# A scan kernel on one core: TensorE subtracts the channel mean, and three small operations leave VectorE

## The chip, the cores and the metric

The kernel runs on 1 core of one Trainium2 chip. The metric is the time of one execution in microseconds of the device; lower is better. Three runs of the kernel before took 17888.45, 17902.42 and 17912.59 us, the median is 17902.42 us. A fourth execution was profiled.

## The reference, cut to what matters

The input x has 4 images of 256 channels and 128 x 128 points, in f32. Two layers are added to it, each on a group norm of what stands there: x = x + conv(gn(x)), and then x = x + mamba(gn(x)). The change touches the second layer alone. It treats the 16384 points of an image as a sequence of tokens:

```
x_norm = layernorm(x_flat, g_norm, b_norm)          # over the 256 channels of a token
xs     = four chunks of 64 channels, each a sequence of its own
xz     = xs @ W_in.T;  xc, z = halves of 128
xc     = silu(causal conv of 4 taps over time + b_conv)
dt     = softplus(x_dbl[:RK] @ W_dt.T + b_dt);  Bm, Cm: 16 states each
h      = exp(dt * A) * h + dt * Bm * xc             # a scan over time, for 128 channels x 16 states
y      = (sum over states of h * Cm + xc * D_par) * silu(z)
ym     = y @ W_outp.T
yn     = layernorm(ym, g_norm1, b_norm1)            # over 64 channels: the second norm
yn     = gelu(yn @ W_fc1.T + b_fc1) @ W_fc2.T + b_fc2
ym     = yn + skip_scale * xs                       # the mixing sum
out    = silu(batch-norm scale and shift of (ym @ W_out))
```

## The kernel before, in words

Three stages follow each other. The first reads x for its statistics, the second computes the convolution layer and stores its result x1 in HBM, the third is the second layer. The change touches only the third (and its constants).

The third stage works in units of 512 tokens, 128 of them (4 images of 32). The 256 channels are two tiles of 128 partitions (j = 0, 1). A unit has two halves j, and each half 32 scans: two chunks c of 64 channels, 16 states n each. So a unit is 64 steps q = 0 to 63 on VectorE, and each step is one multiplication (`drive_q`, line 1103: the B row times dt*x into PSUM, issued one step ahead) and one scan (`scan_q`, line 1112). Beside that, for each step, ScalarE makes the decay exp(dt*A) (line 640), issued six steps ahead, GpSimd multiplies the scan's result by the C row (`product`, line 423), and TensorE sums the products into PSUM with an identity matrix (`total`, line 848), four steps behind. Scans, decays and products have rings of eight buffers.

B and C rows lie in HBM, and the SP queue loads them broadcast over the partitions, two steps at a time, into rings of eight (`load_bc`, line 297). Loads of B and C alternate in one queue: the B load of steps q, q+1 waits until multiplication q-7 is done, and the C load of q, q+1 until product q-7 is done. SP also issues in that order, at the place of a given step, the load of the next unit's x1 (step 0), the shifts of xn for the causal convolution (steps 28 and 40), the stores of B and C (22 and 54) and the store of the result (step 48, behind the loads of 48).

All else of a unit is put between these steps by an order written out by hand: the constants at the top (`F_...`, `B_...`, `U_...`) name the slot s = 0 to 31 of a half at which every engine issues an operation in its own list. `F_` is the front path of the next half (projections, convolution, silu, dt), `B_` the back path of the last half (output projection, second norm, the two layers of the MLP, mixing), `U_` the norm and the result of a unit. An engine works its list in order and waits on semaphores.

Steps that the change touches, as they were: ScalarE applies the group norm to the loaded x1 (`norm_hat`); TensorE forms the mean over 256 channels (`norm_mean`, two matmuls with 1/256, into PSUM bank `V_BANK`); VectorE subtracts it (`norm_centre`, line 1065, slot 5); ScalarE squares (`norm_sq`, line 523); TensorE forms the variance; ScalarE makes rstd; VectorE multiplies by g_norm and rstd (`norm_scale`, line 1072, slots 12 and 30); ScalarE adds the bias (`norm_out`) and makes the skip path xk. In the back path ScalarE writes the second norm's rstd into PSUM, VectorE multiplies (`y_norm`, line 1083, slot 19), TensorE runs the MLP, and VectorE adds xk to its result (`mix_in`, line 1089, slot 28). VectorE also forms dt*x once for every 16 steps (`dt_x`, line 1079, in front of multiplications 0, 16, 32 and 48) and the gate product (`y_gate`, line 1120, slots 5 and 21). dt is made by ScalarE (abs, exp, log) and by GpSimd in three pairs of sums (`relu_plus_e`, `dt_rest`, `dt_sum`, lines 429, 437, 443). The residual x1 is loaded by SP into `xres` and added by GpSimd (`result`, line 449).

## Time and profile before

| what | us |
|---|---|
| median of three runs | 17902.42 |
| the profiled execution | 17908.17 |
| its span, first to last instruction | 17906.5 |
| VectorE busy | 17362.2 (97%) |
| TensorE matmul busy | 14739.6 (82%) |
| GpSimd busy | 13332.3 (74%) |
| ScalarE busy | 12098.0 (68%) |

The names in the rows: PE is TensorE's matmul, PEld its weight load, DVE VectorE, ACT ScalarE, POOL GpSimd, SP SyncE; L1103 is line 1103. Tiles cut from one large buffer all stand as `arena` (B and C rows, decays, scans, products), PSUM as `PS`. One f32 matmul of the program stands as two records of TensorE. Busy time doesn't count the waiting of an engine; where an instruction waited, the rows show idle time in front of it and who released it.

### The profile page before, as it was taken

The page shows a single profiled execution, that of the slowest core. Times are in us where ns is not written, and L with a number is a line of the kernel's source. Part 1 is how long each engine was busy: PE and PEld are TensorE (multiplying, and loading weights), DVE is VectorE, ACT ScalarE, POOL GpSimd, SP SyncE. Part 2 cuts the span into 40 slices and gives each one's busy share as a digit, 9 for nine tenths or more (in the row PEclk, how much of TensorE's full clock was granted, in tenths as well). Part 3 has the DMA queues.
Part 4 walks back from the last instruction along what each step waited for, and adds up shares of the span by engine and source line. Part 5 has one row for each costly group of instructions (what it writes and reads, how often), then busy time and mean ns, then how long its engine had stood idle before and what let it go on. Part 6 is the DMA issues. An engine that isn't in the chain of part 4 may idle for free.

```text
span 17906.5 us, 195737 instructions
## 1 busy us (share of the span) xinstructions
PE 14739.6 (82%) x32306; PEld 5493.1 (31%) x32306; DVE 17362.2 (97%) x19618; ACT 12098.0 (68%) x16084; POOL 13332.3 (74%) x14289
## 2 busy tenths in 40 slices
PE   1777888888888888888888888888888888888888
PEld 0332333333333333333333333333333333333332
DVE  8888999999999999999999999999999999999999
ACT  0112777777777777777777777777777777777776
POOL 0002888888888888888888888888888888888887
PEclk9898999999999999999999999999999999999998
DMA  4234888888888888888888888888888888888887
GB/s 172 111 112 147 285 284 285 283 285 288 282 286 283 283 283 282 285 283 287 283 286 282 289 282 286 282 281 283 283 283 283 284 281 287 284 287 279 287 280 264
DMA packets 1353746, 4807.93 MB, mean 269 GB/s; under 512 B 157016, under 2 KB 157536, under 8 KB 1337312
## 3 DMA queue, kind: packets, MB, share of 16 engines
q1 hardware_dynamic: 1336288, 4740.33, 77.5%
q0 software_dynamic: 17408, 67.11, 1.0%
q14 instruction: 40, 0.33, 0.0%
q8 instruction: 10, 0.16, 0.0%
HBM read 4571.69 MB, written 167.77 MB: 265 GB/s over the span
## 4 chain that ended last, share of the span: by engine, by line
DVE 32%; issue 29%; POOL 15%; ACT 10%; PE 9%; DMA 2%; DVEq 2%; SPq 0%; POOLq 0%; ACTq 0%
DVE arena L1112 17%; POOL arena L423 11%; PE PS L848 5%; DVE arena L1041 4%; DVE PS L1103 4%; ACT arena L640 3%; POOL rlu L429 2%; DMA arena<-bc_scratch 2%; PE PS L845 2%; DVE PS L1079 1%; ACT wlog L587 1%; POOL init L417 1%; ACT vab L585 1%; DVE xl L1065 1%; DVE bnst L915 1%
## 5 line engine op out<-in xcount | busy, mean ns | idle before, releaser
L423 POOL TENSOR_TENSOR arena<-arena 128x512 f32<-128x512 f32 x8192 | 10537.7, 1294 | 1028.1 <-DVE arena L1112 899.0
L1112 DVE TENSOR_TENSOR_SCAN arena<-arena,init,PS 128x512 f32<-128x512 f32 x8192 | 10423.3, 1272 | 2.9 <-ACT arena L640 0.5
L848 PE MATMUL PS<-arena,ident 128*128 128x512 f32 x16384 | 8431.8, 646 | 564.9 <-POOL arena L423 564.7
L640 ACT ACTIVATE arena<-dt,aneg 128x512 f32<-128x512 f32 x8192 | 5468.8, 712 | 1212.9 <-DVE arena L1112 1185.4
L1103 DVE TENSOR_TENSOR PS<-arena,PS 128x512 f32<-128x512 f32 x8192 | 5559.2, 679 | 178.5 <-DVE PS L1079 105.4
L848 PEld LDWEIGHTS PS<-arena,ident 128*128 128x128 f32 x16384 | 3203.9, 205 | 5659.9 <-issue 3590.6
L417 POOL TENSOR_TENSOR init<-arena,keepc 128x2 f32<-128x2 f32 x4096 | 844.6, 206 | 1255.4 <-DVE arena L1112 1253.4
L845 PE MATMUL PS<-xc,dgd 128*128 128x512 f32 x1024 | 849.4, 924 | 901.9 <-DVE yz L1120 901.9
L815 PE MATMUL PS<-yn,wfc 64*128 64x512 f32 x1536 | 806.7, 927 | 611.1 <-DVE yn L1083 611.1
L396 POOL DMA_DIRECT2D x_scratch<-arena x64 | 48.4, 756 | 1578.0 <-DVEq L1045 1543.8
L613 ACT ACTIVATE arena<-PS,cols 128x512 f32<-128x512 f32 x512 | 323.7, 683 | 1311.0 <-PE PS L822 1311.0
L733 PE MATMUL PS<-arena,dgw 128*128 128x512 f32 x2048 | 940.6, 620 | 314.1 <-DVE dgw L1027 170.0
L429 POOL TENSOR_TENSOR rlu<-rlu,vab 128x512 f32<-128x512 f32 x512 | 649.8, 1269 | 652.5 <-ACT vab L577 652.5
L774 PE MATMUL PS<-xn,wconv 128*128 128x512 f32 x2048 | 991.9, 606 | 162.9 <-ACT vab L556 162.9
L1041 DVE SCALAR_TENSOR_TENSOR arena<-arena,w 128x2048 f32<-128x2048 f32 x320 | 752.6, 2352 | 29.2 <-DVE arena L1034 16.6
L505 ACT ACTIVATE arena<-arena,coef 128x2304 f32<-128x2304 f32 (+1 forms) x64 | 145.9, 2280 | 854.7 <-DVEq L1044 854.3
L585 ACT ACTIVATE vab<-wlog 128x1024 f32<-128x1024 f32 x256 | 270.6, 1057 | 649.5 <-POOL rlu L429 649.5
L733 PEld LDWEIGHTS PS<-arena,dgw 128*128 128x128 f32 x2048 | 399.9, 198 | 854.1 <-issue 670.0
L845 PEld LDWEIGHTS PS<-xc,dgd 128*128 128x128 f32 x1024 | 205.2, 250 | 1471.9 <-DVE yz L1120 1471.4
L437 POOL TENSOR_TENSOR rlu<-rlu,wlog 128x512 f32<-128x512 f32 x512 | 650.4, 1270 | 2.4 <-ACT wlog L587 2.4
L443 POOL TENSOR_TENSOR dt<-vab,rlu 128x512 f32<-128x512 f32 x512 | 651.0, 1272 | 0.0
L774 PEld LDWEIGHTS PS<-xn,wconv 128*128 128x128 f32 x2048 | 378.2, 193 | 745.7 <-issue 723.5
(154 smaller groups left out, 13552.9 us busy)
## 6 DMA issues: line engine op xcount, KB each, us to landing
arena<-bc_scratch SPq DMA_DIRECT2D x8192, 512.0 KB, 4.9
xn<-xn SPq DMA_DIRECT2D x512, 128.5 KB, 4.3
arena<-in_x SPq DMA_DIRECT2D x64, 1024.0 KB, 4.5
x_scratch<-arena POOLq DMA_DIRECT2D x64, 1024.0 KB, 4.6
xl<-x_scratch SPq DMA_DIRECT2D x128, 512.0 KB, 7.8
arena<-x_scratch SPq DMA_DIRECT2D x128, 512.0 KB, 5.5
out_y<-fin SPq DMA_DIRECT2D x128, 512.0 KB, 5.9
arena<-in_x SPq DMA_DIRECT2D x48, 1152.0 KB, 4.9
```

The costliest lines, as they stand in the source:

```text
L417: pool.tensor_tensor(init[:, q - 1:q + 1], hst[:, r - 1:r + 1, T - 1:T].rearrange("p r a -> p (r a)"), keepc[:, :].to_broadcast([P, 2]), A ...
L423: pool.tensor_tensor(prod[:, r, :], hst[:, r, :], crep[:, q % RING, :], ALU.mult).then_inc(q_prod, 1)
L429: pool.tensor_tensor(rlu[:, t], rlu[:, t], vab[:, t], ALU.add).then_inc(p_x1, 1)
L640: act.activation(decay[:, q % DEEP, :], dt[:, j, c * T:(c + 1) * T], ACT.Exp, scale=aneg[:, n:n + 1]).then_inc(q_exp, 1)
L733: ins = pe.matmul(PS[:, 4 * (k % 2) + rb, :].rearrange("p (r c) -> p r c", c=WW), dgw[:, j, i, :], xh[k % 2][:, 4 * rb + dy:4 * rb + dy + ...
L774: ins = pe.matmul(W[c], wconv[:, c, k, :], xn[:, j, c, 2 * k + 1:2 * k + 1 + T], start=(k == 0), stop=(k == 1))
L815: ins = pe.matmul(dst, wfc1[c * DM:(c + 1) * DM, h * P:(h + 1) * P], yn[c * DM:(c + 1) * DM, :], start=True, stop=True)
L845: pe.matmul(PS[:, Y_BANK, :], dgd[:, :], xc[:, j, c * T:(c + 1) * T], start=True, stop=False, skip_group_check=True)
L848: pe.matmul(PS[:, Y_BANK, :], ident[:, :], prod[:, q % DEEP, :], start=False, stop=(n == NS - 1), skip_group_check=True).then_inc(q_sum, 1)
L1041: link_b(dve.scalar_tensor_tensor(out=acc, in0=xh[k % 2][:, dy:dy + PR, dx:dx + WW], scalar=w9[:, bass.ds(w0 + tap, 1)], in1=acc, op0=ALU. ...
L1103: dve.tensor_tensor(PS[:, drive_bank(q), :], brep[:, q % RING, :], PS[:, DU_BANK, :], ALU.mult).then_inc(q_drv, 1)
L1112: dve.tensor_tensor_scan(hst[:, q % DEEP, :], decay[:, q % DEEP, :], PS[:, drive_bank(q), :], init[:, q:q + 1], ALU.mult, ALU.add).then_in ...
```

## The change: what it does

TensorE centres x: for each half j, two matmuls with `centre` = I - 1/256 on the half's own tile and `other` = -1/256 on the other tile put x minus its mean into `V_BANK`. ScalarE copies that to SBUF (`xcen`) and squares it from PSUM, half by half, so that the halves follow each other through the one bank. GpSimd multiplies by rstd alone (slots 11 and 30); g_norm becomes the scale of ScalarE's `norm_out` and, times the skip scale, of `skip_path`. The second norm's rstd goes to SBUF (`yrs`), and GpSimd does the product, at slot 15. TensorE adds xk to the MLP's result with an identity, in PSUM, and ScalarE copies it out (`mix_out`). The residual is no longer loaded and added: GpSimd issues a DMA that adds x1 from HBM onto the result in SBUF, and SP's store waits for its landing. Slots are moved, and VectorE's loop head gets a fixed place among the instructions.

```
-F_Z, F_ZC, F_CONV, F_SILU, F_BC, F_BCC, F_DT, F_ABS, F_E, F_LN = 0, 1, 2, 7, 8, 9, 10, 11, 12, 13
-F_X1, F_X2, F_DTS = 12, 15, 18
-B_YZ, B_OUTP, B_YMC, B_YVAR, B_YRSTD, B_YN = LAG + 1, 9, 10, 11, 13, 19
-B_FC1, B_GELU, B_FC1L, B_FC2, B_XI, B_XK = 20, 22, 23, 26, 28, 29
-U_HAT, U_MEAN, U_CEN, U_SQ, U_VAR, U_RSTD, U_XG, U_XN = 3, 4, 5, 6, 7, 8, 12, 14
-U_XG1, U_WOUT, U_FIN, U_RES = 30, 29, 31, 1
+F_Z, F_ZC, F_CONV, F_SILU, F_BC, F_BCC, F_DT, F_ABS, F_E, F_LN = 0, 1, 2, 7, 8, 9, 10, 11, 12, 14
+F_X1, F_X2, F_DTS = 13, 17, 19
+B_YZ, B_OUTP, B_YMC, B_YVAR, B_YRSTD, B_YN = LAG + 1, 9, 10, 11, 13, 15
+B_FC1, B_GELU, B_FC1L, B_FC2, B_XI, B_XK = 18, 20, 21, 24, 26, 29
+U_HAT, U_MEAN, U_SQ, U_VAR, U_RSTD, U_XG, U_XN, U_XN1 = 2, (3, 5), (4, 6), 7, 8, (11, 30), 13, 31
+U_WOUT, U_FIN, U_RES = 29, 31, 3
...
-            def load_res(u):
-                sp.wait_ge(u_res, u + 1)
-                sp.dma_start(xres.rearrange("p (a j t) -> p a j t", a=1, j=NJ),
-                             x1s[bass.ds(u, 1)].rearrange("u p j t -> p u j t")).then_inc(u_xr, 16)
-
             def store_out(b, t, u):
-                sp.wait_ge(u_res, u + 2)
+                sp.wait_ge(u_res, u * 16 + 16)
...
             def result(u):
                 pool.wait_ge(u_fin, u + 1)
-                pool.wait_ge(u_xr, (u + 1) * 16)
-                for j in range(NJ):
-                    ins = pool.tensor_tensor(fin[:, j, :], xres[:, j * T:(j + 1) * T], fin[:, j, :], ALU.add)
-                ins.then_inc(u_res, 1)
+                pool.dma_start(fin[:, :, :].rearrange("p (a j) t -> p a j t", a=1),
+                               x1s[bass.ds(u, 1)].rearrange("u p j t -> p u j t"), accum_op=ALU.add).then_inc(u_res, 16)
+
+            def y_norm(u, j):
+                pool.wait_ge(p_yrs, 2 * u + j + 1)
+                pool.tensor_tensor(yn[:, :], yn[:, :], yrs[:, :], ALU.mult).then_inc(p_yn, 1)
+
+            def norm_scale(u, j):
+                pool.wait_ge(u_rstd, u + 1)
+                wait(pool, p_xk, 2 * (u - 1) + j + 1)
+                pool.tensor_tensor(xhat[:, j, :], xcen[:, j * T:(j + 1) * T], rstd[:, :], ALU.mult).then_inc(u_xg, 1)
...
-            def norm_sq(u):
-                act.wait_ge(u_cen, u + 1)
-                wait(act, p_x2, 4 * u - 2)
-                act.activation(wlog[:, :], xl[:, :], ACT.Square).then_inc(u_sq, 1)
+            def norm_sq(u, j):
+                act.wait_ge(u_cen, 2 * u + j + 1)
+                if j == 0:
+                    wait(act, p_x2, 4 * u - 2)
+                    wait(act, u_xg, NJ * u)
+                act.activation(xcen[:, j * T:(j + 1) * T], PS[:, V_BANK, :], ACT.Copy)
+                act.activation(wlog[:, j * T:(j + 1) * T], PS[:, V_BANK, :], ACT.Square).then_inc(u_sq, 1)
...
+            def mix_out(u, j):
+                act.wait_ge(p_f2, 2 * u + j + 1)
+                act.activation(xi[:, j, :], PS[:, V_BANK, :], ACT.Copy).then_inc(p_xi, 1)
...
-            def norm_mean(u):
-                pe.wait_ge(u_hat, u + 1)
-                wait(pe, p_xi, 2 * u - 3)
-                pe.matmul(V, mean256[:, :], xl[:, 0:T], start=True, stop=False)
-                pe.matmul(V, mean256[:, :], xl[:, T:2 * T], start=False, stop=True).then_inc(u_mean, 1)
+            def norm_centre(u, j):
+                if j == 0:
+                    pe.wait_ge(u_hat, u + 1)
+                    wait(pe, p_xi, 2 * u - 3)
+                else:
+                    pe.wait_ge(u_sq, 2 * u + 1)
+                for i in range(NJ):
+                    ins = pe.matmul(V, (centre if i == j else other)[:, :], xl[:, i * T:(i + 1) * T],
+                                    start=(i == 0), stop=(i == NJ - 1))
+                ins.then_inc(u_cen, 1)
...
             def fc2(u, j):
+                pe.wait_ge(p_xk, 2 * u + j + 1)
                 pe.wait_ge(p_gel, 2 * u + j + 1)
                 for h in range(2):
                     for c in range(2):
-                        ins = pe.matmul(PS[c * DM:(c + 1) * DM, V_BANK, :], wfc2[:, h, :], gel[h][:, c * T:(c + 1) * T],
-                                        start=(h == 0), stop=(h == 1))
+                        pe.matmul(PS[c * DM:(c + 1) * DM, V_BANK, :], wfc2[:, h, :], gel[h][:, c * T:(c + 1) * T],
+                                  start=(h == 0), stop=False)
+                for c in range(2):
+                    rows = slice(c * DM, (c + 1) * DM)
+                    ins = pe.matmul(PS[rows, V_BANK, :], ident[rows, rows], xk[rows, j, :], start=False, stop=True)
                 ins.then_inc(p_f2, 1)
...
-            def norm_centre(u):
-                dve.wait_ge(u_mean, u + 1)
-                for j in range(NJ):
-                    ins = dve.tensor_tensor(xl[:, j * T:(j + 1) * T], xl[:, j * T:(j + 1) * T], PS[:, V_BANK, :],
-                                            ALU.subtract)
-                ins.then_inc(u_cen, 1)
-
-            def norm_scale(u, j):
-                dve.wait_ge(u_rstd, u + 1)
-                wait(dve, p_xk, 2 * (u - 1) + j + 1)
-                dve.scalar_tensor_tensor(out=xhat[:, j, :], in0=xl[:, j * T:(j + 1) * T], scalar=c_gn[:, j:j + 1],
-                                         in1=rstd[:, :], op0=ALU.mult, op1=ALU.mult).then_inc(u_xg, 1)
...
-            def y_norm(u, j):
-                dve.wait_ge(p_yrs, 2 * u + j + 1)
-                dve.tensor_tensor(yn[:, :], yn[:, :], PS[:, V_BANK, :], ALU.mult).then_inc(p_yn, 1)
-
-            def mix_in(u, j):
-                s = 2 * u + j
-                dve.wait_ge(p_f2, s + 1)
-                dve.wait_ge(p_xk, s + 1)
-                dve.tensor_tensor(xi[:, j, :], PS[:, V_BANK, :], xk[:, j, :], ALU.add).then_inc(p_xi, 1)
...
-            with dve.Fori(1, NU - 1) as u:
+            with nc.Fori(1, NU - 1, engines=bass.OrderedEngineSet([mybir.EngineType.DVE]),
+                         head_slot={mybir.EngineType.DVE: 0}) as u:
                 emit(u)
```

## Rows read from the trace of the kernel before

**Rows 1.** The page: busy us of each engine, share of the span, instructions.
```profile
PE 14739.6 (82%) x32306; PEld 5493.1 (31%) x32306; DVE 17362.2 (97%) x19618; ACT 12098.0 (68%) x16084; POOL 13332.3 (74%) x14289
```

**Rows 2.** Two stretches: start:end, length, engines' busy us, granted clock, DMA share, GB/s.
```profile
0.00:1685.50 1685.50, 971.98 (x2130) 417.10 (x2130) 1399.90 (x1193) 176.95 (x114) 59.26 (x88) 0.91 0.35 128
1685.50:17906.50 16221.00, 13767.66 (x30176) 5076.01 (x30176) 15962.25 (x18426) 11921.02 (x15971) 13273.06 (x14201) 0.92 0.83 283
```

**Rows 3.** VectorE's groups: count, busy us, mean ns, idle us before, and who ended it.
```profile
L1103 DVE TENSOR_TENSOR PS<-arena,PS 128x512 f32<-128x512 f32 x8192 | 5559.2, 679 | 178.5 <-DVE PS L1079 105.4 <-DMA arena<-bc_scratch 63.8
L1079 DVE TENSOR_TENSOR PS<-dt,xc 128x512 f32<-128x512 f32 x512 | 480.6, 939 | 26.9 <-POOL dt L443 26.9
...
L1072 DVE SCALAR_TENSOR_TENSOR xhat<-xl,cols,rstd 128x512 f32<-128x512 f32 x256 | 186.2, 728 | 5.7 <-ACT rstd L529 5.7
L1089 DVE TENSOR_TENSOR xi<-PS,xk 128x512 f32<-128x512 f32 x256 | 172.7, 675 | 57.1 <-PE PS L828 56.8
L1083 DVE TENSOR_TENSOR yn<-yn,PS 128x512 f32<-128x512 f32 x256 | 169.8, 663 | 4.8 <-ACT PS L605 4.8
L1065 DVE TENSOR_TENSOR xl<-xl,PS 128x512 f32<-128x512 f32 x256 | 163.3, 680 | 10.7 <-PE PS L749 10.7
```

**Rows 4.** VectorE's timeline in one unit: start us, duration us, instruction, idle time before.
```profile
8048.61 0.67 DVE L1120 TENSOR_TENSOR yz<-PS,sz 128x512 f32<-128x512 f32 x1
...
8058.06 0.68 DVE L1103 TENSOR_TENSOR PS<-arena,PS 128x512 f32<-128x512 f32 x1
8058.64 1.27 DVE L1112 TENSOR_TENSOR_SCAN arena<-arena,init,PS 128x512 f32<-128x512 f32 x1
8059.83 0.68 DVE L1103 TENSOR_TENSOR PS<-arena,PS 128x512 f32<-128x512 f32 x1
...
8061.60 0.67 DVE L1089 TENSOR_TENSOR xi<-PS,xk 128x512 f32<-128x512 f32 x1
8062.71 0.70 DVE L1103 TENSOR_TENSOR PS<-arena,PS 128x512 f32<-128x512 f32 x1 [0.44 <-DMA arena<-bc_scratch]
...
8066.27 0.73 DVE L1072 SCALAR_TENSOR_TENSOR xhat<-xl,cols,rstd 128x512 f32<-128x512 f32 x1
8066.92 1.77 DVE L1079 TENSOR_TENSOR PS<-dt,xc 128x512 f32<-128x512 f32 x1
```

**Rows 5.** GpSimd's timeline in the same unit; x2 is two instructions in one row.
```profile
8036.61 1.27 POOL L429 TENSOR_TENSOR rlu<-rlu,vab 128x512 f32<-128x512 f32 x1 [4.46 <-ACT vab L577]
...
8054.49 2.53 POOL L423 TENSOR_TENSOR arena<-arena 128x512 f32<-128x512 f32 x2
...
8057.09 2.54 POOL L423 TENSOR_TENSOR arena<-arena 128x512 f32<-128x512 f32 x2
...
8066.44 1.69 POOL L423 TENSOR_TENSOR arena<-arena 128x512 f32<-128x512 f32 x1 [0.20 <-DVE arena L1112]
```

**Rows 6.** The SP queue's timeline in the same unit: issues of DMAs.
```profile
8055.83 0.32 SPq L297 DMA_DIRECT2D arena<-bc_scratch  x1
8056.25 1.12 SPq L322 DMA_DIRECT2D xn<-xn  x2
8057.48 1.28 SPq L297 DMA_DIRECT2D arena<-bc_scratch  x2
```

**Rows 7.** Groups of the other engines, columns as in rows 3.
```profile
L449 POOL TENSOR_TENSOR fin<-arena,fin 128x512 f32<-128x512 f32 x256 | 320.1, 1273 | 22.7 <-ACT fin L628 22.7
...
L597 ACT ACTIVATE yn<-PS 128x512 f32<-128x512 f32 x256 | 152.4, 595 | 185.2 <-PE PS L799 185.2
...
L523 ACT ACTIVATE wlog<-xl 128x1024 f32<-128x1024 f32 x128 | 135.3, 1057 | 374.7 <-DVE xl L1065 374.7
...
L748 PE MATMUL PS<-xl,mean 128*128 128x512 f32 x256 | 131.7, 597 | 7.9 <-ACT xl L515 7.9
```

**Rows 8.** DMA issues of the page: queue, count, KB each, median us to landing.
```profile
x_scratch<-arena POOLq DMA_DIRECT2D x64, 1024.0 KB, 4.6
xl<-x_scratch SPq DMA_DIRECT2D x128, 512.0 KB, 7.8
```

More of the change, by code:

```diff
@@ L165, in build @@
         c_kb = sb("c_kb", [P, NJ])
+        c_kg = sb("c_kg", [P, NJ])
+        yrs = sb("yrs", [P, T])
+        xcen = sb("xcen", [P, 2 * T])
+        centre = sb("centre", [P, P])
+        other = sb("other", [P, P])
         xk = sb("xk", [P, NJ, T])
@@ L656, in emit @@
                         if exists(bu):
-                            for step, at in ((y_copy, B_YMC), (y_rstd, B_YRSTD), (gelus, B_GELU)):
+                            for step, at in ((y_copy, B_YMC), (y_rstd, B_YRSTD), (gelus, B_GELU), (mix_out, B_XI)):
                                 if s == at:
@@ L873, in emit @@
                         if j == 0:
-                            if s == U_MEAN and exists(u + 1):
-                                norm_mean(u + 1)
+                            for i in range(NJ):
+                                if s == U_MEAN[i] and exists(u + 1):
+                                    norm_centre(u + 1, i)
                             if s == U_VAR and exists(u + 1):
```

55 lines of the change are left out of this document (26 added, 29 removed).

## The prediction, written before the changed kernel was timed

> **What bounds the kernel now.** I read the busy shares first: VectorE is busy 17362 of 17906.5 us, TensorE 82%, GpSimd 74%, ScalarE 68% [rows 1]. The stretches then show where: up to 1685.5 us nothing of this change runs, and after it 128 units take 16221 us, of which VectorE is busy 15962, or 98% [rows 2]. A unit costs 126.7 us with filling and draining. VectorE's groups say what it does there [rows 3], and its timeline gives what an instruction really takes: a multiplication (0.68) and its scan (1.27) follow each other every 1.77 us (8058.06 to 8059.83), so each instruction's step is some 0.09 us shorter than its printed duration [rows 4]. So an instruction taken from VectorE's list is worth its step, as long as nothing that it waits for comes late. That second half decides this case, so I looked for what VectorE already waits for. It is little, and one item is telling: 63.8 us for the B rows, or 0.50 us a unit [rows 3], seen as 0.44 us in front of multiplication 30 [rows 4].
>
> **Removed from VectorE.** Per unit, by the means of [rows 3] less 0.09 each: two subtractions of the mean at 680 ns, 2 x 0.59 = 1.18; two second-norm products at 663, 2 x 0.57 = 1.15; two mixing sums at 675, 2 x 0.59 = 1.17; two scalings, 2 x 0.65 (8066.27 to 8066.92 [rows 4]) = 1.30. Sum 4.80 us. With them go their own waits, 57.1 + 10.7 + 5.7 + 4.8 = 78.3 us in all, 0.61 us a unit [rows 3].
>
> **The stall between VectorE and GpSimd.** The multiplication of dt by x would take some 675 ns by the other VectorE products of its shape [rows 3], but takes 1.77 us where it follows a scaling (8066.92) [rows 4], and GpSimd's product beside it takes 1.69 instead of 1.27 us [rows 5]. Both VectorE instructions read two operands from SBUF. The mean of dt by x is 939 ns over four a unit [rows 3], so this costs 4 x 0.265 = 1.06 us a unit. The scalings go, but GpSimd gets more to do and is more often in the middle of something when the four remaining ones come. I leave 1.06 as it is: between 0 and 4 x 1.1 = 4.4 us if each met the worst case, nearest to the row's own mean.
> The Trainium skill (SBUF — State Buffer, Who interferes with whom) says that a VectorE instruction with two SBUF inputs and a GpSimd instruction that reads SBUF exclude each other for a whole instruction, whichever came first. The trace agrees (1.77 us). It speaks against moving work to GpSimd: with the stall growing as GpSimd's share, 0.88 for 0.82, the sum would be 0.08 us a unit worse.
>
> **Added on GpSimd.** Two scalings and two products at 1273 ns (the price of the residual sum, also three streams of 512) come, two residual sums go, and an accumulating DMA is issued, for which I allow as much as one of these instructions [rows 7]: 3 x 1.27 = 3.8 us on 13273 / 128 = 103.7 us a unit [rows 2]: 107.5 us, under the 122 that come out below. As a whole it doesn't bound. Its position does.
> The SP queue sends C rows only when GpSimd has freed their place, and B rows stand behind them. In the unit shown, GpSimd's idle time ends at 8036.61 with the first dt sum after product 12; six side sums and products 13 to 21 follow, product 21 ends at 8055.76 (first half of 8054.49) [rows 5], C load 28 goes at 8055.83, two shifts of xn at 8056.25, B load 30 at 8057.48 [rows 6], and VectorE starts multiplication 30 at 8062.71, 0.44 late [rows 4]. From product 21 to multiplication 30 is therefore 6.95 us, whatever VectorE does.
> After the change the stretch begins after product 11, holds eight side instructions (scaling, dt sums two by two, the second-norm product) and products 12 to 21: 8 x 1.22 + 10 x 1.30 (8054.49 to 8057.09 is two) = 22.8 us. Product 11 ends 2.06 us before the end of product 12 (8036.61 - 4.46 = 8032.15) [rows 5], at 8030.1, less the 1.18 us of subtractions ahead of it: 8028.9. Without any wait product 21 would end at 8051.7. But the dt sums wait for ScalarE's exponential, which now ends at 8036.5, and which GpSimd would want 1.2 + 2.6 us after 8028.9, at 8032.7. ScalarE comes earlier by its wait for VectorE's subtraction, 374.7 / 128 = 2.9 us; it does more there: four half-width passes at 0.6 us for one of 1.06, +1.3 us [rows 7]. Net 1.6 us earlier, and up to 2.9 if the first half hides in its idle time. I take 2.2: exponential at 8034.3, a wait of 1.6 us, product 21 at 8053.3, multiplication 30 not before 8060.3. VectorE alone would be there at 8062.71 - 0.44 less what is removed ahead of it (1.18 + 0.65 + 0.58 + 0.59 = 3.0): 8059.3. The wait is 1.0 us here, and 1.4 with the longer landings of other units (the same queue takes up to 7.8 us for 512 KB [rows 8]). Against 0.5 now I charge +0.9 us a unit; 0 if the exponential comes in time, +2.7 if it comes no earlier than now.
>
> **Added on TensorE and ScalarE.** Two more logical matmuls for centring, each two records at 597 ns [rows 7] that follow each other closer than that, and two 64-row ones a half in the mixing: some 4 us a unit, at most 8. TensorE's 13768 / 128 = 107.6 us [rows 2] become 112 to 116 of 122; its records are pipelined, so this leaves room. It sets the end only if VectorE's gate product (last total of a half) has to wait for it: now the first layer of the MLP is issued behind that total, afterwards ahead of it, and waits for GpSimd's second-norm product. By the times above that product is the eighth instruction of the stretch (four of 1.22, four of 1.30) and ends at 8028.9 + 1.6 + 10.1 = 8040.6. The gate product of slot 21 stood at 8048.61 [rows 4] and comes 2.4 us earlier, at 8046.2; 5.6 us remain for three logical matmuls and a total, eight records of 0.6, 4.8 us even one after the other. I charge nothing; without that room it would be 1 to 2 us a unit. ScalarE gets 1.3 us and two copies at 0.6: 11921 / 128 = 93.1 [rows 2] and 2.5 of 122; it issues its decays six steps ahead (6 x 1.77 = 10.6 us), so nothing.
>
> **The residual by accumulating DMA.** The load of x1 leaves the SP queue, a gain for its neighbours of at most the 0.5 us already counted. The store, which stands in SP's queue ahead of B load 50, now waits for a landing. From GpSimd's slot 35, where it is issued, to multiplication 50 are 14 steps of 1.77, 25 us; B load 50 takes up to 7.8 and the issues 1. A landing of up to 16 us is hidden. The same bytes take 7.8 us as a load in this stage, and 1 MB from GpSimd's queue took 4.6 us in the quiet stage [rows 8]; an accumulation isn't in the trace. Charge 0; beyond 16 us each us is one us a unit.
> The Trainium skill (DMA: Bandwidth & Descriptors, Anatomy of one DMA — SWDGE path) gives about 2.0 us plus the bytes at 436 GB/s, 4.4 us for 1 MB, and the 4.6 agree; 512 KB would be an estimate of 3.2 us, for plain copies.
> VectorE's loop head gets a fixed place; none of its groups shows idle time laid to the loop [rows 3], so 0.
>
> **Sum.** -4.80 - 0.61 + 0.9 = -4.51 us a unit; 128 units: -577 us. The profiled execution took 17908.2 us (span 17906.5), 5.8 more than the median of the runs shown: 17331 us.
>
> **Rivals.**
> A, the late load takes the gain of the first half of each unit: the exponential comes no earlier, because ScalarE and TensorE now hand the mean back and forth twice through one PSUM bank. For it: four passes where there was one, and a place where VectorE waits already. Against it: the 2.9 us wait on VectorE that goes. +2.7 instead of +0.9: 1.8 x 128 = 230 us: 17561, and with a gate wait of 1 us 17689.
> B, slower than before: the accumulating DMA lands late and the store holds the SP queue, with the B and C loads behind it. It decides from 16 us; at 16 + 4.5 = 20.5 us all is lost, at 25 us the unit is 4.5 us longer than now: 18484. For it: it reads both operands among loads that keep the DMA engines 83% busy [rows 2]; twice 7.8 is just 16. Against it: 7.8 for the plain load.
> C, the change does more: no late load, no stall on the shared port: -4.80 - 0.61 - 1.06 - 0.50 = -6.97 us, 17016.
>
> **How the numbers follow.** Forecast (17150 to 17480) 0.58, A 0.22, C and its neighbourhood below 17150 0.07, B and other losses 0.10, no change 0.03. Range for 8 in 10: 17120 to 17660, from two thirds of the way to C up to nearly A with its gate wait. Faster by over 0.2% (what this measurement tells from none) 0.87, within 0.2% 0.03, slower 0.10.
>
> **What would show it.** The four groups gone from VectorE, its share of the span still above 96%: the forecast. An idle time in front of the multiplication, released by the DMA of B rows, of 100 to 250 us in all: the +0.9; over 350: A. The dt-x product's mean near 0.94: the port term; above 1.3 the term was too small. Idle time of SP's store released by the accumulating DMA and a landing over 16 us: B. Wrong altogether if the gate product or the scan gets idle time of hundreds of us: then the second norm's way over GpSimd is late, which I counted as hidden.

## The result, and the profile after

The changed kernel takes 17492.15 us (median of four runs, 17484.07 to 17498.98); the kernel before, run beside it, takes 17905.42 us (17888.45 to 17912.59). The ratio is 0.977, with an interval of 0.9753 to 0.9787. That is faster by 413 us. The time lies 161 us above the 17331 forecast, inside the range of 17120 to 17660, and 12 us beyond the band of 17150 to 17480 that had the chance of 0.58.

The page of the profile after, busy time by engine, answers to [rows 1]:

```profile
PE 15152.8 (87%) x33842; PEld 5676.7 (32%) x33842; DVE 16748.0 (96%) x18597; ACT 12367.2 (71%) x16724; POOL 13684.8 (78%) x14673
```

The two stretches, cut where VectorE's first scan starts, with the columns of [rows 2]:

```profile
0.00:1695.90 1695.90, 973.23 (x2134) 418.49 (x2134) 1398.13 (x1192) 178.44 (x117) 61.76 (x90) 0.91 0.35 127
1695.90:17496.00 15800.10, 14179.60 (x31708) 5258.23 (x31708) 15349.85 (x17406) 12188.75 (x16608) 13623.03 (x14583) 0.90 0.87 291
```

The third stage shrank from 16221.0 to 15800.1 us, by 3.29 us a unit. The two halves of that number tell different things. VectorE's busy time in the stage fell by 15962.25 - 15349.85 = 612.4 us, or 4.78 us a unit; the sum had 4.80. Its idle time in the stage rose from 258.75 to 450.25 us, by 191.5; the sum had +0.29 us a unit, 37 us. So the instructions were priced right and the waits were not. VectorE's groups say which waits, columns as in [rows 3]:

```profile
L1114 DVE TENSOR_TENSOR PS<-arena,PS 128x512 f32<-128x512 f32 x8192 | 5547.0, 677 | 294.1 <-DMA arena<-bc_scratch 177.4 <-DVE PS L1100 106.3 <-issue 1.4
...
L1100 DVE TENSOR_TENSOR PS<-dt,xc 128x512 f32<-128x512 f32 x512 | 481.5, 940 | 44.9 <-POOL dt L439 44.9
L1131 DVE TENSOR_TENSOR yz<-PS,sz 128x512 f32<-128x512 f32 x512 | 344.1, 672 | 122.9 <-PE PS L877 122.9
```

The gate product's group in the kernel before:

```profile
L1120 DVE TENSOR_TENSOR yz<-PS,sz 128x512 f32<-128x512 f32 x512 | 341.4, 667 | 2.8 <-PE PS L848 2.8
```

VectorE's waits, one row for each instruction and what it waited for: us in total, times, longest us.

```profile
DVE PS L1114 <- DMA arena<-bc_scratch: 177.4, 127, 3.3
...
DVE yz L1131 <- PE PS L877: 122.9, 127, 3.3
...
DVE PS L1100 <- POOL dt L439: 44.9, 1, 44.9
```

The wait for the B rows went from 63.8 to 177.4 us, 1.39 us a unit. That is the forecast's own number. The gate product (line 1131 now) had 2.8 us of idle time before and has 122.9, once in nearly every unit; the forecast charged it at nothing. The dt-x product (dt*x, line 1100 now) has a mean of 940 ns after 939, and its one wait of 44.9 us (26.9 before) comes ahead of the first scan, while the pipeline fills.

The balance of the idle time in the third stage: +120.1 for the gate product, +113.6 for the B rows, -63.6 for the four removed groups, +22.3 behind VectorE's last instruction (11.0 us before, 33.3 now, as the last unit's second norm and mixing sum run on other engines), and -0.9 elsewhere. The sum is 191.5. The other 14.7 us of the removed groups' 78.3 stood ahead of the first scan, as that one wait for dt does; the stretch up to there is 10.4 us longer all the same.

### The profile page after: what moved, and what is told of

Its sections match the earlier page's. It is cut to its first block, busy times and chain, and to the rows that moved or that the text cites. A ratio compares the mean times of both kernels' runs of the same rounds, so it can differ in the third digit from the quotient of the medians.

```text
span 17496.0 us, 198937 instructions
## 1 busy us (share of the span) xinstructions
PE 15152.8 (87%) x33842; PEld 5676.7 (32%) x33842; DVE 16748.0 (96%) x18597; ACT 12367.2 (71%) x16724; POOL 13684.8 (78%) x14673
## 4 chain that ended last, share of the span: by engine, by line
PE 26%; DVE 22%; issue 20%; POOL 16%; ACT 14%; DMA 1%; DVEq 1%; POOLq 0%; ACTq 0%; SPq 0%
POOL arena L419 13%; DVE arena L1123 12%; PE PS L877 12%; ACT arena L657 5%; DVE arena L1075 4%; PE PS L799 2%; PE PS L772 2%; PE PS L874 2%; DVE PS L1114 2%; ACT xn L559 1%; PE PS L847 1%; POOL rlu L425 1%; PE PS L854 1%; ACT vab L569 1%; PE PS L807 1%
## 5 line engine op out<-in xcount | busy, mean ns | idle before, releaser
L877 PE MATMUL PS<-arena,ident 128*128 128x512 f32 x16384 | 8231.1, 639 | 3.5 <-POOL arena L419 3.2
L1114 DVE TENSOR_TENSOR PS<-arena,PS 128x512 f32<-128x512 f32 x8192 | 5547.0, 677 | 294.1 <-DMA arena<-bc_scratch 177.4
L413 POOL TENSOR_TENSOR init<-arena,keepc 128x2 f32<-128x2 f32 x4096 | 777.8, 190 | 943.4 <-DVE arena L1123 941.9
L840 PE MATMUL PS<-yn,wfc 64*128 64x512 f32 x1536 | 759.2, 853 | 677.2 <-POOL yn L448 677.2
L632 ACT ACTIVATE xi<-PS 128x512 f32<-128x512 f32 x256 | 152.8, 597 | 1091.6 <-PE PS L858 1091.6
L847 PE MATMUL PS<-yn,wfc 64*128 64x512 f32 x512 | 530.1, 1137 | 453.4 <-ACT arena L623 452.6
L874 PE MATMUL PS<-xc,dgd 128*128 128x512 f32 x1024 | 804.2, 878 | 82.0 <-DVE yz L1131 79.2
L425 POOL TENSOR_TENSOR rlu<-rlu,vab 128x512 f32<-128x512 f32 x512 | 648.6, 1267 | 141.4 <-ACT vab L590 132.1
```

The costliest lines, as they stand in the source:

```text
L413: pool.tensor_tensor(init[:, q - 1:q + 1], hst[:, r - 1:r + 1, T - 1:T].rearrange("p r a -> p (r a)"), keepc[:, :].to_broadcast([P, 2]), A ...
L425: pool.tensor_tensor(rlu[:, t], rlu[:, t], vab[:, t], ALU.add).then_inc(p_x1, 1)
L840: ins = pe.matmul(dst, wfc1[c * DM:(c + 1) * DM, h * P:(h + 1) * P], yn[c * DM:(c + 1) * DM, :], start=True, stop=True)
L874: pe.matmul(PS[:, Y_BANK, :], dgd[:, :], xc[:, j, c * T:(c + 1) * T], start=True, stop=False, skip_group_check=True)
L877: pe.matmul(PS[:, Y_BANK, :], ident[:, :], prod[:, q % DEEP, :], start=False, stop=(n == NS - 1), skip_group_check=True).then_inc(q_sum, 1)
L1114: dve.tensor_tensor(PS[:, drive_bank(q), :], brep[:, q % RING, :], PS[:, DU_BANK, :], ALU.mult).then_inc(q_drv, 1)
```

## Why the gate product waits

The gate product of line 1131 needs the last total of a chunk from TensorE. Early in the second half (slot 37 of the unit's 64) that total stands on TensorE behind half of the next convolution. (Slots of VectorE are counted here by its scans: what stands between scans 30 and 31 is at slot 30.) Of the four gate products of a unit only this one waits in the changed kernel: 119.6 us of the 122.9 are at slot 37, the other 3.3 behind the last scan. TensorE's timeline around it in one unit of the kernel before, in which scan 29 starts at 9328.44 (start us, duration us, instruction, idle time before):

```profile
9336.52 1.54 PE L764 MATMUL PS<-xn,win 64*128 64x512 f32 x4 [3.48 <-ACT fin L628]
...
9341.05 1.88 PE L774 MATMUL PS<-xn,wconv 128*128 128x512 f32 x4
9342.77 1.02 PE L848 MATMUL PS<-arena,ident 128*128 128x512 f32 x2
```

VectorE in the same unit, the scaling, the dt-x product and the gate product:

```profile
9331.40 0.73 DVE L1072 SCALAR_TENSOR_TENSOR xhat<-xl,cols,rstd 128x512 f32<-128x512 f32 x1
9332.05 1.77 DVE L1079 TENSOR_TENSOR PS<-dt,xc 128x512 f32<-128x512 f32 x1
...
9346.43 0.67 DVE L1120 TENSOR_TENSOR yz<-PS,sz 128x512 f32<-128x512 f32 x1
```

The same unit of the kernel after, in which scan 29 starts at 9142.78; TensorE first:

```profile
9153.40 1.13 PE L789 MATMUL PS<-xn,win 64*128 64x512 f32 x4 [1.46 <-ACT fin L645]
...
9156.94 1.98 PE L799 MATMUL PS<-xn,wconv 128*128 128x512 f32 x4 [0.50 <-ACT vab L569]
9158.76 1.02 PE L877 MATMUL PS<-arena,ident 128*128 128x512 f32 x2
```

GpSimd's second scaling, ScalarE's norm output that waits for it, and VectorE's gate product:

```profile
9147.49 1.27 POOL L453 TENSOR_TENSOR xhat<-xcen,rstd 128x512 f32<-128x512 f32 x1
```
```profile
9148.85 1.64 ACT L559 ACTIVATE xn<-xhat,cols 64x512 f32<-64x512 f32 x2 [2.38 <-POOL xhat L453]
```
```profile
9159.81 0.69 DVE L1131 TENSOR_TENSOR yz<-PS,sz 128x512 f32<-128x512 f32 x1 [0.71 <-PE PS L877]
```

TensorE's projection waits for ScalarE's final pass (`fin`). ScalarE works its list in order, and that pass stands behind the norm output, which waits for the scaling.

Count from scan 29 in both. Before, the scaling ended at +3.7, the projection (L764) began at +8.1, the totals ended at +15.4 (9343.79), and VectorE came to the gate at +18.0: 2.6 us to spare. After, the scaling, now behind product 30 on GpSimd, ends at +6.0, the projection begins at +10.6, the totals end at +17.0 (9159.78), and VectorE is there at +16.3. The chain is 1.65 us later and VectorE 1.7 earlier, because its own scaling (0.65) and the stall of the dt-x product behind it (1.77 against 0.68, 1.1) are gone. 2.6 - 1.65 - 1.7 is -0.7, the idle time that the row shows. Half of what turned the room into a wait is the gain itself.

## The experiments

Each kernel is the changed one with the edit shown; ratios are to the kernel before, run beside it.

### The B load one place earlier

```diff
-            def load_bc(u, g):
+            def load_row(u, g, w):
...
+            def load_bc(u, g):
+                nu, ng = (u, g + 1) if g + 1 < 2 * NQ // RGRP else (u + 1, 0)
+                if exists(nu):
+                    load_row(nu, ng, 0)
+                load_row(u, g, 1)
```

> The changed kernel with one edit: SP sends each B load one place earlier, ahead of the C load it stood behind, so that B rows no longer wait for GpSimd's products. Theory 1 (the late B load comes from its place behind the C load, which waits for product 21 at the end of GpSimd's burst): the 177 us that VectorE waits for B rows fall under 30 us. Of the 1.39 us a unit some comes back at the gate product of slot 37, which now waits 123 us in all: if its wait stays as it is, 177 - 30 = about 150 us are gained, 17340 us; if the wait only moves there, 17450. Rival (the loads land late because the DMA engines are 87% busy and a landing takes 5.5 us instead of 4.9): the order doesn't matter, VectorE still waits over 120 us for B rows and the time stays at 17490.

Measured: 17458.39 us, ratio 0.9757 [0.9741, 0.9774]. VectorE's groups of this kernel, the multiplication, the dt-x product and the gate product:

```profile
L1121 DVE TENSOR_TENSOR PS<-arena,PS 128x512 f32<-128x512 f32 x8192 | 5560.0, 679 | 116.6 <-DVE PS L1107 106.3 <-issue 1.3
L1107 DVE TENSOR_TENSOR PS<-dt,xc 128x512 f32<-128x512 f32 x512 | 549.5, 1073 | 47.0 <-POOL dt L446 47.0
...
L1138 DVE TENSOR_TENSOR yz<-PS,sz 128x512 f32<-128x512 f32 x512 | 344.9, 674 | 210.2 <-PE PS L884 210.2
```

The wait for the B rows is gone, 177 us of it, so its place behind the C load was the cause. The kernel gains only 34, by medians; the two intervals overlap. The gate product's idle time rose by 87 us and the dt-x products' busy time by 68 (at slot 30 from 678 to 1171 ns): these two take back 155 of the 177.

### The convolution behind the totals

```diff
-F_Z, F_ZC, F_CONV, F_SILU, F_BC, F_BCC, F_DT, F_ABS, F_E, F_LN = 0, 1, 2, 7, 8, 9, 10, 11, 12, 14
+F_Z, F_ZC, F_CONV, F_SILU, F_BC, F_BCC, F_DT, F_ABS, F_E, F_LN = 0, 1, 4, 7, 8, 9, 10, 11, 12, 14
```

> The changed kernel with one edit: TensorE issues the convolution at slots 4 and 5 instead of 2 and 3, behind the last two totals of the half before. Theory 1 (the gate product of slot 37 waits because its last total stands behind the first convolution, which waits for ScalarE's copy of z, which is late since ScalarE waits for GpSimd's second scaling): VectorE's 123 us of idle time before the gate product fall under 15 us, and the time falls by up to 110 us, to 17380, less what the B load takes back. Rival (TensorE as a whole is late, with 14180 us busy and a clock of 0.90): the total comes no earlier, the idle time stays above 100 us and the time within 30 us of 17490.

Measured: 17301.76 us, ratio 0.9669 [0.9653, 0.9685], the fastest kernel here: its interval lies wholly below that of the changed kernel. The dt-x product and the gate product:

```profile
L1100 DVE TENSOR_TENSOR PS<-dt,xc 128x512 f32<-128x512 f32 x512 | 411.4, 804 | 44.8 <-POOL dt L439 44.8
L1131 DVE TENSOR_TENSOR yz<-PS,sz 128x512 f32<-128x512 f32 x512 | 342.6, 669 | 19.4 <-PE PS L877 19.4
```

TensorE issues the last totals ahead of the convolution, and the gate's idle time falls from 122.9 to 19.4 us (under 15 were expected), of which none is left at slot 37: it was this order that made it wait. The gain is 190 us, more than the 103 of the gate and more than the 110 expected. Another 70 us come from the dt-x product, 940 to 804 ns: the one at slot 46 no longer meets a running GpSimd sum and takes 680 ns instead of 1712, in the mean over 118 units. At slot 62 the mean rises from 675 to 1167.

### Both edits together

> Both edits, the B loads one place earlier and the convolution at slots 4 and 5. Theory 1: both waits go, and with them 177 + 123 = 300 us less some 40 that stay: 17230 us. VectorE's idle time in the third stage is then that of the dt-x products alone. Rival (TensorE or the DMA engines bound the unit by now): it comes out no better than the better of the two single edits.

Measured: 17528.38 us, ratio 0.9798 [0.9781, 0.9814], 227 us slower than the later convolution alone. Neither of the two waits is there (gate 36.5 us, B rows none), and still the theory missed; the rival's time came, but for a reason that it did not name. The dt-x product, group and the longest case of slot 30:

```profile
L1107 DVE TENSOR_TENSOR PS<-dt,xc 128x512 f32<-128x512 f32 x512 | 774.1, 1512 | 46.5 <-POOL dt L446 46.5
```
```profile
9144.48 4.74 DVE L1107 TENSOR_TENSOR PS<-dt,xc 128x512 f32<-128x512 f32 x1
9149.42 0.70 DVE L1121 TENSOR_TENSOR PS<-arena,PS 128x512 f32<-128x512 f32 x1 [0.20 <-DVE PS L1107]
```

GpSimd meanwhile:

```profile
9144.79 0.20 POOL L420 TENSOR_TENSOR init<-arena,keepc 128x2 f32<-128x2 f32 x1
9144.93 2.50 POOL L426 TENSOR_TENSOR arena<-arena 128x512 f32<-128x512 f32 x2
9147.39 1.28 POOL L460 TENSOR_TENSOR xhat<-xcen,rstd 128x512 f32<-128x512 f32 x1
9151.38 0.19 POOL L420 TENSOR_TENSOR init<-arena,keepc 128x2 f32<-128x2 f32 x1 [2.72 <-DVE arena L1130]
```

dt-x is issued while a product of GpSimd runs, and it is still there when two more products and the scaling have come and gone; it ends 0.55 us after the scaling, and then GpSimd idles for 2.72 us because it needs the next scan. Both engines lose. This unit is the extreme one of 118 (units 5 to 122): in 83 dt-x lasted until the running instruction and two more were done, 3.6 us in the mean, and in 34 it came in after the running one, 1.2 us.

The wait for the B rows just ahead (slot 28) had given GpSimd the time to run out of work before dt-x came (slot 30). With the later convolution alone, GpSimd is in the middle of a product or a scaling when that dt-x is issued in 12 of the 118 units, and the mean is 688 ns; here, with the wait taken away, it is in all 118, and the mean is 2940.

### The shifts behind the B load

Made on the kernel with the later convolution; the B load comes earlier by another way.

```diff
-S_LOADX, S_STORE, S_SHIFT = 0, 22, (28, 40)
+S_LOADX, S_STORE, S_SHIFT = 0, 22, (32, 40)
```

> The kernel with the later convolution (17301 us), with the two shifting DMAs of the first half moved on SP's queue from before the B load of multiplication 30 to behind that of 32. They hold the queue for 1.2 us just ahead of the late B load. Theory: the idle time laid to the B rows falls from 178.9 us to below 60, and VectorE gets 0.9 us a unit or more, unless the dt-x product of slot 30 takes it: 17190 us if it doesn't. Rival: it only moves to the exclusive port, as with the earlier B load: the dt-x mean rises from 804 to above 1000 ns, and the time stays within 50 of 17300.

Measured: 17515.42 us, ratio 0.9781 [0.9765, 0.9798]. The multiplication, whose wait for the B rows is down to 3.0 us, and the dt-x product, from VectorE's groups:

```profile
L1114 DVE TENSOR_TENSOR PS<-arena,PS 128x512 f32<-128x512 f32 x8192 | 5531.2, 675 | 120.2 <-DVE PS L1100 106.2 <-DMA arena<-bc_scratch 3.0 <-issue 1.9
L1100 DVE TENSOR_TENSOR PS<-dt,xc 128x512 f32<-128x512 f32 x512 | 784.8, 1533 | 44.9 <-POOL dt L439 44.9
```

The same as with both edits: 176 us of waiting removed, 373 us of stalled dt-x product in their place. The rival named this, but not its size: the time is 214 us above the later convolution's, not within 50. Two different ways of sending the B load earlier end in the same stall, so it is not a matter of how SP's queue is arranged.

### The scaling out of the run

The kernel with both edits, GpSimd's second scaling one slot later:

```diff
-U_HAT, U_MEAN, U_SQ, U_VAR, U_RSTD, U_XG, U_XN, U_XN1 = 2, (3, 5), (4, 6), 7, 8, (11, 30), 13, 31
+U_HAT, U_MEAN, U_SQ, U_VAR, U_RSTD, U_XG, U_XN, U_XN1 = 2, (3, 5), (4, 6), 7, 8, (11, 31), 13, 31
```

> The kernel with both the earlier B load and the later convolution (17528 us), with GpSimd's second scaling one slot later, behind product 31. There the dt-x product of slot 30 lasted 4.74 us in the unit that I looked at, until the end of three GpSimd instructions that followed each other without a gap, two products and this scaling. Theory: VectorE doesn't get the shared port between two GpSimd instructions that follow each other directly, only when GpSimd has nothing left to run; product 31 needs a scan that comes after dt-x, so the scaling leaves the run, which becomes one instruction (1.27 us) shorter: the step of slot 30 falls from 4.91 to about 3.6, the mean of the dt-x product from 1512 to about 1190 ns, and the time by 128 x 1.27 = 163 us to about 17365. Rival: the stall is one instruction's wait and the rest is something else: the dt-x mean stays above 1400 and the time at 17530; if the scaling's delay reaches the gate product, its idle time rises above 150 us.

Measured: 17692.43 us, ratio 0.9882 [0.9866, 0.9899]: a miss. At slot 30 the step from scan to scan did fall from 4.93 to 3.62 us in the mean over 118 units, as expected. But the gate product's idle time rose to 232.2 us, as the last sentence of the expectation feared, and the dt-x product of slot 62 now takes 2888 ns (1120 before this edit) in nearly every unit, so that the mean over all four stays at 1470. The case at slot 30 in one unit, VectorE and then GpSimd:

```profile
9230.33 1.18 DVE L1107 TENSOR_TENSOR PS<-dt,xc 128x512 f32<-128x512 f32 x1
```
```profile
9229.67 2.96 POOL L426 TENSOR_TENSOR arena<-arena 128x512 f32<-128x512 f32 x2
```

Here dt-x does get in between two products that follow each other directly: it ends at 9231.51, and the second product takes 1.73 instead of 1.27 us. Of the 118 units, dt-x came in after the first product in 74, after the second in 42 and after a third instruction in 2. With both edits and the scaling in its old place it came in after the first in 34 and after the third in 83. So the theory that VectorE never gets in between holds only in part; what decides it is left open.

### The scaling earlier, and nothing else

```diff
-U_HAT, U_MEAN, U_SQ, U_VAR, U_RSTD, U_XG, U_XN, U_XN1 = 2, (3, 5), (4, 6), 7, 8, (11, 30), 13, 31
+U_HAT, U_MEAN, U_SQ, U_VAR, U_RSTD, U_XG, U_XN, U_XN1 = 2, (3, 5), (4, 6), 7, 8, (11, 27), 13, 31
```

> GpSimd's second scaling goes three slots earlier, from 30 to 27, and nothing else. Theory: the gate product of slot 37 waits because its total stands on TensorE behind the convolution, which needs ScalarE's norm output, which needs this scaling; three slots are about 5.5 us and the wait has a mean of 0.96 and seldom more than 4, so its 122.9 us of idle time fall below 30, and the time to 17390 us or less; lower still if the stall of slot 46 goes as it did with the later convolution. Rival: another wait sets the convolution (ScalarE's final pass, or the store that it waits for); the gate's idle time stays above 90 us and the time within 30 of 17490.

Measured: 17463.71 us, ratio 0.9755 [0.9739, 0.9771]; the gate's idle time is 56.8 us, between the two. In the unit that answers to the one above, GpSimd and ScalarE:

```profile
9129.40 1.27 POOL L453 TENSOR_TENSOR xhat<-xcen,rstd 128x512 f32<-128x512 f32 x1 [3.55 <-ACT xk L638]
```
```profile
9126.12 0.60 ACT L632 ACTIVATE xi<-PS 128x512 f32<-128x512 f32 x1 [4.40 <-PE PS L858]
...
9134.09 1.28 ACT L645 ACT_TABLE_LOAD   x1 [1.46 <-PE PS L865]
```

The scaling is one link of the chain: moved, it takes half of the gate's wait away. It couldn't come three slots earlier, because it waits 3.55 us for ScalarE's skip path, which stands behind ScalarE's copy of the mixing sum, which waits 4.40 us for TensorE. And once it is early, ScalarE's final pass waits 1.46 us for TensorE's output layer, which needs that mixing sum. In this unit the chain to the convolution has a second strand, through the mixing sum, that ends hardly earlier than the first. The gain is 28 us by medians, with intervals that overlap, and not 66: the dt-x product of slot 30 went from 678 to 1011 ns, 43 us.

### The second norm's product on VectorE again, in two forms

Both leave the product at slot 18 of VectorE's list. First with rstd in SBUF, as the changed kernel has it:

```diff
-                pool.wait_ge(p_yrs, 2 * u + j + 1)
-                pool.tensor_tensor(yn[:, :], yn[:, :], yrs[:, :], ALU.mult).then_inc(p_yn, 1)
+                dve.wait_ge(p_yrs, 2 * u + j + 1)
+                dve.tensor_tensor(yn[:, :], yn[:, :], yrs[:, :], ALU.mult).then_inc(p_yn, 1)
```

> The changed kernel with one part undone: the second norm's product goes back to VectorE, at slot 18, still from SBUF. By VectorE's list alone it costs 2 x 0.58 us a unit, 148 us: 17640 (the reading that each instruction is worth its step). Theory 1 (what the instruction frees on VectorE in the first half is only waited for at the late B load, and GpSimd's burst is 1.22 us shorter without it): in the first half the wait before multiplication 30 falls from 1.4 us to nothing, -1.4 x 128 = -179, and +148 for the steps: 17460 to 17500, no slower than the whole change.

Measured: 17831.13 us, ratio 0.9966 [0.9953, 0.9978]: both expectations missed. The product takes twice its old time, and its second operand now lies in SBUF. To tell that from the place in the list, then with rstd in PSUM, as it was before the change:

```diff
-                act.activation(yrs[:, :], ysq[:, :], ACT.Exp, scale=-0.5).then_inc(p_yrs, 1)
+                act.activation(PS[:, V_BANK, :], ysq[:, :], ACT.Exp, scale=-0.5).then_inc(p_yrs, 1)
...
-                dve.tensor_tensor(yn[:, :], yn[:, :], yrs[:, :], ALU.mult).then_inc(p_yn, 1)
+                dve.tensor_tensor(yn[:, :], yn[:, :], PS[:, V_BANK, :], ALU.mult).then_inc(p_yn, 1)
```

> The second norm's product on VectorE as in the run that put it back there, but its rstd comes from PSUM (as in the kernel before) instead of SBUF. That run took 17831 us, with the product at 1354 ns. Theory of the exclusive port: with one operand in PSUM the product needs 660 to 700 ns, about 0.67 us less twice a unit, 128 x 1.35 = 172 us, so 17660 or a little less. Rival: the 1354 ns came from the place in the list (the product waiting for ScalarE), not from the operand: the mean stays above 1100 ns and the time near 17830.

Measured: 17632.48 us, ratio 0.9852 [0.9836, 0.9869]. The product in the first kernel and in the second:

```profile
L1098 DVE TENSOR_TENSOR yn<-yn,yrs 128x512 f32<-128x512 f32 x256 | 346.5, 1354 | 4.9 <-ACT yrs L612 4.9
```
```profile
L1098 DVE TENSOR_TENSOR yn<-yn,PS 128x512 f32<-128x512 f32 x256 | 169.7, 663 | 4.8 <-ACT PS L612 4.8
```

The same instruction in the same slot takes 1354 ns with both operands in SBUF and 663 with one in PSUM: 0.69 us twice a unit, 177 us, and the two kernels differ by 199. With PSUM the undo costs 140 us against the changed kernel; two steps of 0.57 us a unit, as the sum had them, are 147. The waits shift underneath: the B rows 177.4 to 38.9, the gate 122.9 to 222.9. So the 140 is a sum in which a shorter and a longer wait nearly offset each other; the steps at slots 18 and 50 themselves are 0.59 us longer each.

One thing more shows here. The wait for the B rows has mostly gone, and the dt-x product of slot 30 stays at 676 ns in the mean, with no product or scaling of GpSimd running when it is issued in any of 118 units. GpSimd has one product less to do ahead of it and is done earlier. So the late B load and the stall both come from GpSimd's being late; with less work on it, the one goes without the other in its place.

### The mixing sum on VectorE again, in two slots

```diff
-                        pe.matmul(PS[c * DM:(c + 1) * DM, V_BANK, :], wfc2[:, h, :], gel[h][:, c * T:(c + 1) * T],
-                                  start=(h == 0), stop=False)
...
-                    ins = pe.matmul(PS[rows, V_BANK, :], ident[rows, rows], xk[rows, j, :], start=False, stop=True)
+                        ins = pe.matmul(PS[c * DM:(c + 1) * DM, V_BANK, :], wfc2[:, h, :], gel[h][:, c * T:(c + 1) * T],
+                                        start=(h == 0), stop=(h == 1))
...
-                act.activation(xi[:, j, :], PS[:, V_BANK, :], ACT.Copy).then_inc(p_xi, 1)
+                dve.tensor_tensor(xi[:, j, :], PS[:, V_BANK, :], xk[:, j, :], ALU.add).then_inc(p_xi, 1)
```

> The mixing sum goes back from TensorE and ScalarE to VectorE (in the slot where ScalarE copied); the other edits stay. Theory (the prediction's price): two steps of 0.59 us a unit come back, 128 x 1.17 = 150 us, and the gate product's idle time stays near 123: 17640 us. Rival: ScalarE's copy, which waits 1091.6 us in all for TensorE and holds everything behind it on ScalarE, is what makes the chain to the gate product late; then the gate's idle time falls below 40 us and the time comes out near 17550 or less.

Measured, at slot 26: 18317.72 us, ratio 1.0231 [1.0214, 1.0248], the only kernel slower than the one before. The gate product and the mixing sum:

```profile
L1129 DVE TENSOR_TENSOR yz<-PS,sz 128x512 f32<-128x512 f32 x512 | 346.9, 677 | 339.2 <-PE PS L869 339.2
L1098 DVE TENSOR_TENSOR xi<-PS,xk 128x512 f32<-128x512 f32 x256 | 177.1, 692 | 622.6 <-PE PS L849 622.6
```

Both theories missed the slot: in the changed kernel the second layer ends on TensorE in slot 28, here VectorE stands for it from slot 26, and 622.6 us go there. Then at slot 29:

> The mixing sum on VectorE again, but three slots later than in the run before, where VectorE waited 622.6 us for TensorE's second layer because that layer ends only in slot 28. Theory (the prediction's price, two steps of 0.59 us): the wait for the layer is below 30 us, the gate product's idle time stays at 100 to 150 us, and the time is 17490 + 150 = 17640 us. Rival 1: with ScalarE free of the copy the chain to the gate product comes earlier, its idle time falls below 40, 17540. Rival 2: the later sum delays ScalarE's final pass and with it the convolution; the gate's idle time rises above 200 and the time above 17730.

Measured: 17629.65 us, ratio 0.9848 [0.9832, 0.9865]:

```profile
L1129 DVE TENSOR_TENSOR yz<-PS,sz 128x512 f32<-128x512 f32 x512 | 342.8, 670 | 138.5 <-PE PS L869 138.5
L1098 DVE TENSOR_TENSOR xi<-PS,xk 128x512 f32<-128x512 f32 x256 | 169.9, 664 | 16.7 <-PE PS L849 16.7
```

The price of the forecast, +150, is met with +137, and both rivals fall: the gate's idle time stays where it was. It doesn't follow that ScalarE's waiting is harmless, since ScalarE isn't freed by the edit; its skip path now stands for the sum instead of its copy for the layer:

```profile
ACT xk L634 <- DVE xi L1098: 1031.5, 254, 6.5
```

That row is of ScalarE's waits, in this kernel; in the changed kernel the copy's row is 1091.6 us. Three slots in a list written out by hand are worth 688 us.

### The accumulating DMA five slots later, and the loop head

```diff
-U_WOUT, U_FIN, U_RES = 29, 31, 3
+U_WOUT, U_FIN, U_RES = 29, 31, 8
```

> GpSimd issues the accumulating DMA five slots later. The prediction allowed a landing of 16 us before SP's store, and the B load behind it, would be late; the landing takes 9.8 us in the changed kernel. Five slots are about 9 us, so the transfer ends as if it took 18.8. Theory: the cover is what was worked out, 2.8 us a unit show in front of multiplication 50 as idle time released by the B rows, 128 x 2.8 = 355 us, about 17850 us. Rival: the cover is longer, since B load 50 is issued well ahead of its need: the time stays at 17490, and the idle time laid to the B rows stays near 177 us.

Measured: 17496.53 us, ratio 0.9774 [0.9758, 0.9791], no difference: the theory missed, and the rival holds. SP's wait for it at the store, and the DMA's row on this kernel's page (size, median us to landing):

```profile
SPq L307 <- DMA fin<-x_scratch: 598.1, 128, 45.7
```
```profile
fin<-x_scratch POOLq DMA_DIRECT2D x128, 512.0 KB, 7.1
```

SP now stands about 4.3 us a unit at the store (598.1 less the 45.7 of the last store, over 127), and VectorE's wait for the B rows stays at 171.5 us. In one unit of the changed kernel the DMA is issued 69.7 us after scan 0 and the store goes at 82.5; here the store goes at 87.0, and nothing is late. So a landing of 17.3 us from the old place is hidden; the 16 us of the prediction were a little short, and the 9.8 us of the changed kernel are far inside. What a landing beyond the cover costs no run shows.

```diff
-            with nc.Fori(1, NU - 1, engines=bass.OrderedEngineSet([mybir.EngineType.DVE]),
-                         head_slot={mybir.EngineType.DVE: 0}) as u:
+            with dve.Fori(1, NU - 1) as u:
```

> VectorE's loop without the fixed place of its head. Theory (prediction): the head costs and gives nothing, 17490 us within 30. Rival: the place of the head hides a fetch at every turn of the loop; then each of 126 turns costs 0.5 us or more, 17555 or above, with idle time at the first instruction of the loop.

Measured: 17482.35 us, ratio 0.9766 [0.975, 0.9783]: the place of the loop head is worth nothing here.

## Why the prediction was right, and where it was not

**Removed instructions: right.** 4.80 us a unit in the sum, 4.78 in VectorE's busy time. Two of the four prices were tested one at a time: the mixing sum (150 expected, 137 measured) with waits that hardly moved, and the second norm's product (147, 140), where the time agrees in part because two waits offset each other. VectorE's share of the span is 95.7%, slightly under the 96% that was named as a sign.

**The late B load: right in cause and size, its parts less so.** 1.4 us a unit in the sum, 1.39 in the rows, by the stretch on GpSimd that was worked out. But GpSimd waits for ScalarE's exponential 0.9 us a unit in this stretch instead of 1.6, and from product 21 to multiplication 30 are 7.8 us in the mean instead of 6.95 and the 0.4 allowed for longer landings. The two errors have opposite signs, so that the total is nearer than its parts is luck. What the sum did not say is what the removal of this wait costs: with the convolution early, 34 us of the 177 were gained; with it late, the kernel became 214 to 227 us slower, as the stall at slot 30 came in its place.

**The stall between VectorE and GpSimd: right in its sum, not in its place.** The mean of the dt-x product stayed (939, 940 ns). But, by means over 118 units, the stall left slot 30 (1404 ns before, 678 after) and went to slot 46 (974 to 1712). The term held because one gain and one loss were equal; it moved between 804 and 1533 ns as the experiments shifted VectorE by a microsecond or two. That the equality was not reasoned out makes it luck too. The Trainium skill (SBUF — State Buffer, SBUF: two separate sides) says that of a VectorE instruction with two SBUF inputs and a GpSimd instruction that reads SBUF, whichever starts first gets the shared ports for its whole instruction. The trace agrees that whole instructions are waited for, but not with the order: with both edits, in 83 of 118 units two GpSimd instructions that began after dt-x, by the profile's start times, were done before it, and in the 4.74 us case three, the first of which began 0.45 us after dt-x.

**The gate product: wrong, and this is the step that failed.** "I charge nothing; without that room it would be 1 to 2 us a unit": it measured 122.9 us, 0.96 a unit. The prediction spoke of the last total of a half, which the gates at slots 5 and 37 wait for, but the times that it worked out are those of the gate at slot 21, behind the first layer of the MLP, and there they hold: no idle time at that slot. The gate at slot 37 was left out. The forecast had moved the scaling to GpSimd behind product 30, had ScalarE, the projection and the convolution downstream of it, and had VectorE earlier; it asked only whether GpSimd as a whole had time. With 0.94 us a unit more, the 120 us by which this wait grew, the sum would have been 17451. The sign named for this error, idle time of hundreds of us at the gate, came at 122.9; the cause named with it, the second norm's way over GpSimd, was not the one.

**Waits that go with the instructions: mis-sized.** 78.3 us were taken off, as if all of them recurred in each unit. In the kernel before, 47.9 are spread over the units, in front of the mixing sum. The other 30.4 are single waits in the filling and the draining: 8.9 and 1.7 of the centring, 5.7 of the scaling, 4.8 of the second norm's product and 9.2 of the mixing sum. The filling and the draining did not get shorter with them: the stretch ahead of the third stage grew by 10.4 us where the sum took off 14.7, and the time behind VectorE's last instruction grew by 22.3. With these the sum is 17451 + 14.7 + 10.4 + 22.3 = 17498; the profiled execution took 17497.5 us.

**Rivals.** A did not happen: the exponential came early enough (GpSimd's dt sums waited 652.5 us for ScalarE before and 132.1 after). B did not happen: the page of the changed kernel has 9.8 us for the accumulating DMA's landing, 7.3 for the load of [rows 8] that took 7.8. C named the late load and the stall as what could still be gained; the experiments show why the two can't be had together by moving the load alone, and that with less work on GpSimd the late load shrinks without the stall at slot 30.

## What to carry to other kernels

When an instruction leaves the engine that sets the pace, follow every product of the moved instruction to the next place where that engine waits, at each slot where it stands, and subtract the gain itself from the room that you find there: the engine arrives earlier by what you saved. Before removing a wait, look at what the other engines do in it: a wait of VectorE in which GpSimd finishes its work can be worth more than it costs. And a total of waits in the profile of before is a gain only as far as the waits recur in every unit; single waits of the filling and the draining may come back in another place.

## What the runs showed of the hardware

A VectorE product of 128 x 512 with both operands in SBUF took 674 to 678 ns in the mean at slots where GpSimd left it alone (14, 30 and 62 of the changed kernel), and 3.6 us, once 4.74, where GpSimd had two or three instructions ready behind the running one; the same shape with one operand in PSUM took 663 ns in the same slot where two SBUF operands took 1354. In that stall, at slot 30 with both edits, GpSimd instructions that began after VectorE's were served first in 84 of 118 units, and in 34 VectorE came in behind the running one. The accumulating DMA of 512 KB landed in 9.8 us (median) where it was issued, and in 7.1 us some 9.5 us later in the unit; the plain load of the same size took 7.3 us in the changed kernel.
